# One opening block for constants, bias table, folded norm and cleared buffers; patch tables zeroed during the first attention

## The diff under test

A single block, `open_attention`, takes the place of the bias, fold, constants, scale and clearing blocks. Its buffers lie in tiles that the attention uses later. In the bias table the next piece's hidden product is issued ahead of this piece's output product, and the multiplication by 16 is done by piece. The fold's 32 matmuls come behind the fifth piece. GpSimd does the clears that VectorE did. Windows and zeroed tables move into the large block, behind the load of image 0.

```diff
-    position_bias(k, w, windows)
+    bias_table = nc.dram_tensor("bias_table", [HEADS, REL, REL], F32, kind="Internal")
...
-            load_constants(k, [
-                (w1_raw[C:P, :], w["L0_ffn_W1"]), (b1[:], w["L0_ffn_b1"]), (w2[:], w["L0_ffn_W2"]),
...
-            fold_expert_norm(k, "moe0_fold", w1, w1_raw, gain, shift, b1, C)
...
-            load_constants(k, [
-                (w_qkv[:], w["L0_conv_qkv"]), (b_qkv[:], w["L0_conv_qkv_b"]), (w_proj[:], w["L0_conv_proj"]),
...
-            logit_scales(k, scales)
...
-                    nc.vector.memset(nothing[:], 0.0)
-                    nc.vector.memset(value[:], 0.0)
-                    nc.vector.memset(image[:], 0.0)
-                    nc.vector.memset(zero, 0.0).then_inc(cleared.sem, 1)
...
-                    sp.wait_ge(zeroed.sem, 16 * 2 * len(visits))
...
+        open_attention(k, c, w, [
+            (scales[:, 0, :], w["L0_conv_logit_scale"].partition_broadcast(P)),
...
+def open_attention(k, c, w, loads, table, tiles):
...
+    block = nc.Block()
+    with block:
         @block.sync
         def _(sp):
+            sp.dma_start(coords, w["coords"]).then_inc(coords_loaded.sem, 16)
...
+            for to, source in loads:
+                sp.dma_start(to, source).then_inc(rest_loaded.sem, 16)
+            sp.wait_ge(rest_loaded.sem, 16 * len(loads))
+            sp.wait_ge(scaled.sem, len(pieces))
+            sp.dma_start(table[:].rearrange("h a b -> h (a b)"), flat).then_inc(stored.sem, 16)
             sp.wait_ge(stored.sem, 16)
...
+        @block.gpsimd
+        def _(gp):
+            for one in tiles["zeros"]:
+                last = nc.gpsimd.memset(one, 0.0)
...
         @block.tensor
         def _(pe):
+            pe.wait_ge(coords_loaded.sem, 48)
+            hide(0)
+            for n, (s, size) in enumerate(pieces):
+                if n + 1 < len(pieces):
+                    hide(n + 1)
                 pe.wait_ge(relu_done.sem, n + 1)
...
+                nc.tensor.matmul(out_ps[:, n % 2, 0:size], mlp_w2, hidden[:, n % 2, 0:size],
                                  start=True, stop=True).then_inc(out_ready.sem, 1)
+                if n == middle:
+                    pe.wait_ge(fold_loaded.sem, 64)
+                    for i in range(columns):
+                        last = nc.tensor.matmul(moved[:, i:i + 1], w1_raw[C:P, i * P:i * P + P],
+                                                shift[C:P, i * P // width:i * P // width + 1], start=True, stop=True)
+                    last.then_inc(shifted.sem, 1)
...
         @block.vector
         def _(dve):
...
+                if n == middle:
+                    dve.wait_ge(rest_loaded.sem, 16 * len(loads))
+                    v.tensor_scalar(scales, scales, LOG_MAX_SCALE, None, ALU.min).then_inc(capped.sem, 1)
+                    v.tensor_tensor(tiles["w_qkv"], tiles["w_qkv"], tiles["w_id"], ALU.add)
+                    v.tensor_copy(tiles["ident16"], c["ident"][:])
+                if n == middle + 1:
+                    dve.wait_ge(fold_loaded.sem, 64)
...
         @block.sync
         def _(sp):
+            def spread_windows():
+                for j in range(W):
+                    sp.dma_start(windows[:][j], bias_table[:][:, :, W - 1 - j:2 * W - 1 - j]).then_inc(
+                        windows_spread.sem, 16)
+                sp.wait_ge(windows_spread.sem, 16 * W)
+
+            def clear_tables():
+                for v in visits:
+                    for half in range(2):
+                        size = GRID * v.conv.patch // 2
+                        zero = image[0:GRID].rearrange("p a h w -> p (a h w)")[:, 0:size]
+                        sp.dma_start(v.table[:].rearrange("(y x) n -> y (x n)", x=GRID)[:, half * size:half * size + size],
+                                     zero).then_inc(zeroed.sem, 16)
...
                     sp.dma_start(state[:], w["x"][:, at, :]).then_inc(x_loaded.sem, 16)
+                    if isinstance(m, int) and m == 0:
+                        spread_windows()
                     load_bias(0, m)
+                    if isinstance(m, int) and m == 0:
+                        clear_tables()
...
                 before(q, which)
+            sp.wait_ge(zeroed.sem, 16 * 2 * len(visits))
             stage_image(0, 0)
...
+            act.wait_ge(zeroed.sem, 16 * 2 * len(visits))
             place_image(0, 0)
```

More of the change, by code:

```diff
@@ L245, in load_constants @@
     landed.used(16 * len(loads))
[L248 to L277, removed]
 def route_tokens(k, dve, step, logits, logits_centred, exps_ready, turn, r):
@@ L676 @@
 HUGE = 3.0e38
-def position_bias(k, w, windows):
+def open_attention(k, c, w, loads, table, tiles):
     nc = k.nc
-    name = "bias"
+    name = "open"
     pieces = [(s, min(HALF, REL * REL - s)) for s in range(0, REL * REL, HALF)]
[L685 to L698, removed]
+    middle = len(pieces) // 2
+    coords_loaded, fold_loaded, rest_loaded = (
+        k.counter(f"{name}_{n}") for n in ("coords_loaded", "fold_loaded", "rest_loaded"))
+    hidden_ready, relu_done, out_ready, sigmoid_done, scaled = (
+        k.counter(f"{name}_{n}") for n in ("hidden_ready", "relu_done", "out_ready", "sigmoid_done", "scaled"))
+    shifted, folded, capped, exp_done, made, zeros_made = (
+        k.counter(f"{name}_{n}") for n in ("shifted", "folded", "capped", "exp_done", "made", "zeros_made"))
+    stored = k.counter(f"{name}_stored")
+    coords, flat, hidden = tiles["coords"], tiles["flat"], tiles["hidden"]
+    mlp_w1, mlp_w2, hidden_ps, out_ps, moved = (tiles[n] for n in ("mlp_w1", "mlp_w2", "hidden_ps", "out_ps", "moved"))
+    w1, w1_raw, gain, shift, b1, scales = (tiles[n] for n in ("w1", "w1_raw", "gain", "shift", "b1", "scales"))
+    columns, width = w1.shape[1] // P, w1.shape[1] // EXPERTS
+    block = nc.Block()
+    with block:
@@ L700, in _ @@
         @block.sync
         def _(sp):
[L702 to L706, removed]
-            sp.wait_ge(stored.sem, 16)
-            for j in range(W):
-                sp.dma_start(windows[:][j], table[:][:, :, W - 1 - j:2 * W - 1 - j]).then_inc(spread.sem, 16)
@@ L711, in _ @@
-            sp.wait_ge(spread.sem, 16 * W)
+            sp.dma_start(coords, w["coords"]).then_inc(coords_loaded.sem, 16)
+            sp.dma_start(mlp_w1, w["L0_conv_mlp_w1"]).then_inc(coords_loaded.sem, 16)
+            sp.dma_start(mlp_w2, w["L0_conv_mlp_w2"]).then_inc(coords_loaded.sem, 16)
+            for to, source in ((w1_raw[C:P, :], w["L0_ffn_W1"]), (gain[C:P, :], w["L0_ffn_ln_g"]),
+                               (shift[C:P, :], w["L0_ffn_ln_b"]), (b1, w["L0_ffn_b1"])):
+                sp.dma_start(to, source).then_inc(fold_loaded.sem, 16)
@@ new lines, in _ @@
+            for to, source in loads:
[3 more added lines that the diff above has]
+            sp.dma_start(table[:].rearrange("h a b -> h (a b)"), flat).then_inc(stored.sem, 16)
+            sp.wait_ge(stored.sem, 16)
+        @block.gpsimd
+        def _(gp):
+            for one in tiles["zeros"]:
+                last = nc.gpsimd.memset(one, 0.0)
+            last.then_inc(zeros_made.sem, 1)
+            gp.wait_ge(zeros_made.sem, 1)
@@ L713, in _, with hide @@
         @block.tensor
         def _(pe):
-            pe.wait_ge(*loaded.at(48))
-            for n, (s, size) in enumerate(pieces):
+            def hide(n):
+                s, size = pieces[n]
                 if n >= 2:
                     pe.wait_ge(relu_done.sem, n - 1)
-                nc.tensor.matmul(hidden_ps[:, n % 2, 0:size], w1[:], coords[:, s:s + size],
+                nc.tensor.matmul(hidden_ps[:, n % 2, 0:size], mlp_w1, coords[:, s:s + size],
                                  start=True, stop=True).then_inc(hidden_ready.sem, 1)
+            pe.wait_ge(coords_loaded.sem, 48)
@@ L723, in _ @@
                     pe.wait_ge(sigmoid_done.sem, n - 1)
-                nc.tensor.matmul(out_ps[:, n % 2, 0:size], w2[:], hidden[:, n % 2, 0:size],
+                nc.tensor.matmul(out_ps[:, n % 2, 0:size], mlp_w2, hidden[:, n % 2, 0:size],
                                  start=True, stop=True).then_inc(out_ready.sem, 1)
+                if n == middle:
[4 more added lines that the diff above has]
+                    last.then_inc(shifted.sem, 1)
         @block.scalar
@@ L732, in _, with scale @@
                                      ACT.Sigmoid).then_inc(sigmoid_done.sem, 1)
+            act.wait_ge(capped.sem, 1)
+            nc.scalar.activation(scales, scales, ACT.Exp).then_inc(exp_done.sem, 1)
+            act.wait_ge(exp_done.sem, 1)
         @block.vector
         def _(dve):
+            v = nc.vector
+            def scale(n):
+                s, size = pieces[n]
+                dve.wait_ge(sigmoid_done.sem, n + 1)
+                v.tensor_scalar(flat[:, s:s + size], flat[:, s:s + size], 16.0, None, ALU.mult).then_inc(scaled.sem, 1)
             for n, (s, size) in enumerate(pieces):
@@ L739, in _ @@
                     dve.wait_ge(out_ready.sem, n - 1)
```

(70 more changed lines are left out.)

## The program it belongs to

```python
# position bias of the first attention: an MLP over 63 x 63 relative positions
tab = jnp.sign(tab) * (1.0 - jnp.exp(-jnp.abs(tab)))
tab = jax.nn.relu(_lin(tab, mlp_w1, mlp_b1))
tab = _lin(tab, mlp_w2, None).reshape(-1, nh)
bias = tab[idx.reshape(-1)].reshape(N, N, nh).transpose(2, 0, 1)
bias = 16.0 * jax.nn.sigmoid(bias)
scale = jnp.exp(jnp.minimum(logit_scale, jnp.log(1.0 / 0.01)))
attn = attn * scale[None] + bias[None]
...
# first mixture of experts: a gain and a shift per expert, folded into W1 and b1
# deformable convolution: bilinear samples, zero outside the image
sampled = v00 * (1 - wy) * (1 - wx) + v01 * (1 - wy) * wx + v10 * wy * (1 - wx) + v11 * wy * wx
```

## Where the time went without the edit

| | us |
|---|---|
| median of 3 runs | 17731.88 |
| lowest and highest run | 17716.59, 17732.18 |
| profiled execution, own time | 17728.9 |
| its span | 17727.1 |

### Profiler output for the unedited kernel

How to read it: one execution, slowest core, us unless ns; L and a number is a source line. 1 busy time by engine, 2 the same in 40 slices (tenths; PEclk the granted TensorE clock), 3 DMA queues, 4 the chain that set the end, 5 groups by cost and what they waited for, 6 DMA issues and landing times. The chain is left out here.

```text
span 17727.1 us, 166589 instructions
## 1 busy us (share of the span) xinstructions
PE 12520.2 (71%) x49944; PEld 6667.0 (38%) x49944; DVE 11847.8 (67%) x14833; ACT 4786.0 (27%) x7474; POOL 10374.0 (59%) x10837
## 2 busy tenths in 40 slices
PE   5776666666666666666766666676666665899987
PEld 3433343334333333333333334333433342455542
DVE  2235776577557756774677567657765777899975
ACT  2332222222222222222222222222222223222235
POOL 0027777777777777777777777777777774000012
PEclk9887777777777777777876777777777776899988
DMA  1012332233223322332233223222322331000000
GB/s 39 18 27 65 81 96 65 66 86 94 61 70 88 90 60 72 94 85 58 74 93 85 59 77 92 74 63 79 95 68 66 83 96 49 5 1 1 1 6 17
DMA packets 792070, 1106.92 MB, mean 62 GB/s; under 512 B 479968, under 2 KB 587713, under 8 KB 790285
## 3 DMA queue, kind: packets, MB, share of 16 engines
q0 software_dynamic: 440320, 864.71, 18.2%
q1 hardware_dynamic: 350824, 231.19, 5.6%
HBM read 1048.17 MB, written 49.00 MB: 62 GB/s over the span
## 5 line engine op out<-in xcount | busy, mean ns | idle before, releaser
L1833 DVE TENSOR_TENSOR def_patches<-def_patches,def_sums_ps 128x1344 f32<-128x1344 f32 (+3 forms) x1408 | 1974.5, 1402 | 2739.7 <-DMA def_patches<-def1b_table,def_index 762.4
L1158 POOL DMA_INDIRECT def_patches<-def2a_table,def_index x3136 | 2992.4, 954 | 1048.1 <-issue 939.7
L1158 POOL DMA_INDIRECT def_patches<-def2b_table,def_index x3136 | 2972.4, 948 | 1007.2 <-issue 941.6
L1300 PE MATMUL pre_ps<-pre_work,attn_value 128*32 128x128 f32 x18432 | 3206.7, 332 | 0.0
L1835 DVE TENSOR_REDUCE def_sums_ps<-def_patches 128x336 f32<-128x1344 f32 (+3 forms) x1408 | 3093.9, 2197 | 48.5
L1300 PEld LDWEIGHTS pre_ps<-pre_work,attn_value 128*32 128x32 f32 x18432 | 2240.4, 133 | 754.3 <-issue 552.6
L1277 PE MATMUL pre_ps<-attn_turned 64*128 64x512 bf16 x2304 | 841.8, 452 | 2302.4 <-DVE attn_low L1740 2108.9
L1290 PE MATMUL pre_ps<-ident,pre_work 128*128 128x128 f32 x9216 | 1996.1, 354 | 638.5 <-ACT pre_work L1556 610.5
L1556 ACT ACTIVATE pre_work<-pre_logits,attn_low 128x1024 f32<-128x1024 f32 x1152 | 1320.4, 1146 | 3747.3 <-DVE attn_low L1740 3747.0
L1563 ACT ACTIVATE pre_work<-pre_ps 128x512 f32<-128x512 f32 x2304 | 1375.6, 597 | 3291.1 <-PE pre_ps L1290 3283.7
L1740 DVE CUSTOM_DVE_ANT_0 pre_logits<-pre_ps,attn_bias 128x1024 f32<-128x1024 f32 x1152 | 1410.1, 1224 | 883.2 <-PE pre_ps L1277 425.3
(11 more groups left out here) (340 smaller groups left out, 13571.5 us busy)
## 6 DMA issues: line engine op xcount, KB each, us to landing
attn_bias<-bias_windows SPq DMA_DIRECT2D x576, 240.0 KB
def_patches<-def2a_table,def_index POOLq DMA_INDIRECT x3136
def_patches<-def2b_table,def_index POOLq DMA_INDIRECT x3136
def_patches<-def1a_table,def_index POOLq DMA_INDIRECT x1600
def_patches<-def1b_table,def_index POOLq DMA_INDIRECT x1600
def_patches<-def0a_table,def_index POOLq DMA_INDIRECT x576
def_patches<-def0b_table,def_index POOLq DMA_INDIRECT x576
def_stage<-mid_normed SPq DMA_DIRECT2D x34, 256.0 KB
```

The source lines that it names most:

```text
L1158: nc.gpsimd.indirect_dma_start(patches[:, n % BUFFERS, (t - first) * s.patch:(t - first + 1) * s.patch], None, v.table[:], bass.IndirectOf ...
L1300: last = nc.tensor.matmul(back[lane:lane + LANE, t * P:t * P + P], value[:, at, h, :], probs_t[:, i % 2, at * P:at * P + P], start=(at == ...
L1833: step.then(v_.tensor_tensor(corners, corners, over(shares, one), ALU.mult))
```

## Expected

The opening was taken as a sequence with TensorE and VectorE mostly idle, so cuts come off in full: 17731.9 - 145 (earlier first layer norm) + 15 (zeroing delaying the second head's bias) = 17602 us, range 17575 to 17640 us.

## Timing with the edit

| | before | after |
|---|---|---|
| median | 17732.03 us (4 runs) | 17603.17 us (4 runs) |
| lowest and highest run | 17716.59, 17741.54 | 17594.72, 17607.83 |
| profiled execution, own time | 17728.9 us | 17594.7 us |
| its span | 17727.1 us | 17592.9 us |

The account below looks back on a forecast made before the run.

Parts of the forecast that it names:

- The opening, forecast 145 us shorter: Ahead of the first attention: block ends near 51 us, first layer norm starts near 55 us instead of 200.34, 145 us earlier.
- The term of the pipelined bias table: Bias table in the opening: issuing the next hidden product first removes TensorE's 0.77 us ReLU waits, about 4 us less.
- The fold: In the opening block: the folded norm's 32 matmuls add 6.96 us to the bias table's chain.
- The clears on GpSimd: In the opening block: clears run beneath the bias chain; with constants they may hold VectorE a few us at the middle piece.
- The windows hidden: Behind the image load: 24.78 us of window issues; windows and first bias ready near 90 us, scores near 104, no wait.
- The zeroing gives back: First attention, second head's bias: zeroing from about 88 to 162 us shares its queues and delays it; 15 us given back.
- up to 25 us: Second head's bias, asked for near 138 us: the most it may come later than its present exposed wait.
- The reason given: Second head's bias in the first attention: it may come late because it shares queues with the zeroing.
- The rival way, a lower granted clock: TensorE's clock falls earlier and further without the idle opening, losing over 130 us, about 17740 us; slower by over 0.2%: 0.01.

## Looking back

### Why the prediction was right, and which terms were off

The forecast was 17602 us, and the changed kernel took 17603.17 us. Its terms were less exact than their sum.

**The main cause.** The opening, in which nothing of an image had begun and TensorE and VectorE mostly waited (busy 34.9 and 22.3 of the first 197 us), became 150.45 us shorter: the first layer norm started at 49.89 us instead of 200.34. Putting the parts back one after another gives their shares. With windows and zeroing both put back, so that only the merged block remained, it started at 150.67 us: the merged block is worth 49.67 us. With only the zeroing put back it started at 123.41 us: moving the 32 window transfers behind the image load is worth 27.26 us. The rest, 73.52 us, is the zeroing of the patch tables. Image 0, stored at 669.07 us before, was stored at 618.96 us, 592.46 us and, in the changed kernel, at 535.72 us: 50.1, 26.5 and 56.7 us. The merged block's 49.67 us nearly add up from the traces: 47.4 us in which the kernel before loaded, folded and cleared one after the other, less the fold's 6.98 us, which still stand in the chain, plus 7.07 us for the new order of the bias table and 1.87 us for its multiplication by pieces, make 49.4 us.

**The opening, forecast 145 us shorter: it was 150.45 us, and this is the step that missed.** The block was forecast to end near 51 us; in fact the image load, the first thing behind it, was issued at 47.04. The term of the pipelined bias table was mis-sized: I put it at 4 us, from the 0.77 us for which TensorE was shown idle at each of eight pieces, though these gaps alone make 6 us. With the old order put back the layer norm started 7.07 us later. The period from piece to piece, 4.34 us against 3.41, is what should have been read, since the shown gap leaves out what the modelled ends of the matmuls cover. A second term was missing: the multiplication by 16 was one instruction of 2.22 us on the path before, and by pieces its last one takes 0.35 us. The 3.07 us by which the first term was short and the 1.87 us of the second make 4.9 us, nearly all of the miss; the second is read from the traces and was not tried alone. The fold was right: its 6.96 us of matmuls stood on the chain as 6.98. The clears on GpSimd were hidden (done by 12.7 us), and VectorE waited 1.63 us for the constants at the middle piece, where a few us were forecast, 0.67 us of which it waited at the pieces before as well.

**The windows hidden.** Forecast: no wait for the first head's bias. The first biased scores came 49.1 us after the layer norm began, before and after alike. Windows and first bias were forecast to be in place near 90 us. That bias was issued at 74.89 us, and the zeroing behind it began at 76.68 us where 88 was forecast, which cost nothing here but shifted the zeroing by 11 us.

**The zeroing gives back, forecast 15 us: it was about 19 us.** The wait for the second head's bias went from 6.63 to 23.17 us, 16.5 us more; in a second profiled execution of the same kernel it was 25.74 us, 19.1 us more. The two agree in the time from the layer norm to the second head's first scores: 85.29 us before, 104.11 and 104.20 us after, so 18.8 and 18.9 us were given back. With the bias table in its old order it was 101.78 us, 16.5 us given back, so this too varies by some us. The 15 us had no working of their own: they were a choice below the "up to 25 us" of the forecast timeline, in which the zeroing ran from 88 to 162 us and the bias was asked for near 138. It began at 76.68 us and the bias was asked for at 130.93; with its 74 us the zeroing ended near 151 us by estimate, an overlap of 20 us instead of 24. The bias then queued behind nearly all of it, where the forecast let it off with part.

The reason given, that it shares queues with the zeroing, is shown, and more narrowly: the zeroing ran on two of the sixteen DMA engines (share 0.12 to 0.13, 48 to 55 GB/s), and the bias has a share on those two as well, behind it: once it was issued the share rose to 0.48 for 9 us, then fell to 0.11 for the 14 us until it was there. With the same bytes sent from 128 partitions instead of 34 the zeroing moved at up to 398 GB/s and the wait fell to 7.11 us. With the zeroing put back in the opening it was 6.66 us. The Trainium skill, *DMA: Bandwidth & Descriptors*, in the section "Why a DMA increments its semaphore by 16 and not by 1", has the rule behind this: a transfer is split over the largest number of engines up to 16 that divides the slowest dimension of both sides. By that rule 34 rows go to two engines, and 128 partitions to sixteen. The traces agree, with shares of 0.12 and 1.03.

**The rival way, a lower granted clock.** No such loss shows. In one execution a six-microsecond stretch early in the first attention had a granted clock of 0.50, the lower level of 1.2 GHz, where it had been 0.79 before, and the first head took 2.3 us longer. A second execution of the same kernel had 0.82 there, and its first head took no longer than before (28.15 us from first to eighth scores, against 28.35). Over the whole span the granted clock was 0.785 in both, against 0.787 before. The 130 us that the rival needed were nowhere.

**What arrived at the end.** -150.45 and +18.8 make -131.6 us; image 0 was stored 133.4 us earlier (129.4 in the second execution), image 2 136.8 us earlier (127.4), and the medians differ by 128.9 us. These agree within what runs of one kernel differ by: 13 us for the changed kernel, 25 us for the kernel before. With the merged block alone image 0 was stored 50.1 us earlier, but the kernel ended only 28 us earlier (interval of the ratio 0.9974 to 0.9993). In that pair of traces about 20 us went in the loop over image pairs, for a reason that no run here shows; two executions of the changed kernel differ by 17.4 us in the same loop, though in all seven traces with the merged block it was 10 to 27 us longer than in the one of the kernel before. Whether some of the gain is lost there is open.

That 17603.17 fell 1.2 us from the forecast is luck: 5 us too little off the opening and 4 us too little given back cancelled, and the runs of either kernel scatter by ten times that distance.

### What to carry to other kernels

Where nothing of the main work has begun, read the opening as a chain and ask of each link whether the first unit of work needs it; what it doesn't need can be issued behind the first load, and its whole length comes off. Then look at how many DMA engines the moved transfer uses: a share of 0.12 is two engines of sixteen, and everything issued behind it that touches those two waits, however idle the other fourteen are; a shape of 128 partitions removed that here. For a loop of dependent matmuls take the saving from the period between two starts, not from the idle time that is shown. And before a difference of a few us between two traces is given to a change, look at a second execution of one of the kernels: here the same code differed by 2.5 us in its first head and by 17 us in its loop.

### What the runs showed of the hardware

- The same 3.5 MB of zeros took about 74 us from 34 partitions (48 GB/s, share 0.12) and under 16 us from 128 partitions (up to 398 GB/s, share 1.03 to 1.04), and its issuing on SyncE went from about 31 us to about 8 us. The last two narrow ones alone took 10.85 us to issue, the last two wide ones 2.13 us, so a narrow transfer also costs its issuer; why was not tried.
- GpSimd cleared 128 x 6400 words in 5.42 us, where VectorE had taken 5.39 us: for this clear it was as fast.
- The granted clock early in the attention differed between executions of one kernel: 0.50 and 0.82 in the same six microseconds of the changed kernel. From the first head's first scores to its eighth it was 30.63 and 28.15 us there, and 30.16 and 28.17 us in two executions of the kernel with the wide zeroing.
